# Six transformer layers as one stream of 96 tiles, with the MLP cut into pieces between the tiles

**Profiler page.** The page is one execution under the profiler, slowest core; times in us unless marked ns, Lnnn a source line. Parts: engine busy times, 40 slices in busy tenths (PEclk is TensorE's granted clock), DMA queues, the critical chain, the costliest instruction groups (busy, mean ns, idle before and its releaser), DMA issues. The chain is left out here.

```text
span 3940.4 us, 106843 instructions
## 1 busy us (share of the span) xinstructions
PE 2811.7 (71%) x40482; PEld 1837.8 (47%) x40483; DVE 3024.3 (77%) x5520; ACT 2885.5 (73%) x5591; POOL 790.9 (20%) x502
## 2 busy tenths in 40 slices
PE   5366665556655665688878887887788778877887
PEld 2144444444444444455545553555355545544554
DVE  5998989999899889677757766776677667757774
ACT  4999999999999999467646764676477657755764
POOL 0000000000000000143323322342334233423331
PEclk7565656666666666699989998998899999999998
DMA  0000000000000000122212221222122122212221
GB/s 24 3 7 7 8 7 8 8 7 7 7 7 7 7 7 4 49 54 58 60 45 48 58 65 33 55 57 63 39 54 56 54 50 54 57 48 53 56 54 62
DMA packets 92776, 138.95 MB, mean 35 GB/s; under 512 B 32672, under 2 KB 34976, under 8 KB 91168
## 3 DMA queue, kind: packets, MB, share of 16 engines
q1 hardware_dynamic: 92448, 134.54, 14.4%
HBM read 23.27 MB, written 1.05 MB: 6 GB/s over the span
## 5 line engine op out<-in xcount | busy, mean ns | idle before, releaser
L423 ACT ACTIVATE junk_act<-scores,points 128x1024 bf16<-128x1024 f32 x512 | 581.1, 1139 | 21.1 <-DVE points L500 21.1
L371 PE MATMUL ps<-q_stack,k_stack 72*128 72x128 bf16 x2048 | 402.7, 285 | 179.1 <-ACT exps_t_a L438 175.9
L358 PE MATMUL ps<-k_stack,q_stack 72*128 72x512 bf16 x512 | 226.3, 559 | 418.8 <-DMA k_stack<-k_parts 224.6
L1174 PE MATMUL ps<-w_qkv,x_tile 128*128 128x512 f32 x768 | 401.0, 649 | 143.1 <-DVEq L1532 71.4
L1394 ACT ACTIVATE exps_b<-ps,less_max,rnorm_q_scaled 128x64 f32<-128x64 f32 x1536 | 464.1, 440 | 27.3 <-DVE less_max L1548 24.1
L1128 POOL TENSOR_TENSOR k_cos<-k_normed,rotary_scaled 128x1024 f32<-128x1024 f32 x96 | 225.8, 2352 | 1153.3 <-DVE k_normed L1517 890.0
L373 PE MATMUL ps<-minus_ident,drops 128*128 128x128 bf16 x2048 | 405.9, 286 | 0.0
L371 PEld LDWEIGHTS ps<-q_stack,k_stack 72*128 72x128 bf16 x2048 | 271.4, 134 | 254.7 <-issue 239.7
L1544 DVE TENSOR_REDUCE max_b<-ps 128x16 f32<-128x1024 f32 x96 | 117.6, 1225 | 328.0 <-PE ps L1214 328.0
L438 ACT ACTIVATE exps_t_a<-ps 128x512 f32<-128x512 f32 x512 | 281.7, 589 | 94.6 <-PE ps L373 94.5
L1372 ACT ACTIVATE squares<-ps 128x1024 f32<-128x1024 f32 x192 | 196.5, 1024 | 190.4 <-PE ps L1174 163.9
(11 more groups left out here) (207 smaller groups left out, 6470.0 us busy)
## 6 DMA issues: line engine op xcount, KB each, us to landing
v_windows<-v_tok SPq DMA_DIRECT2D x1536, 64.0 KB
w_qkv<-b_wqkv SPq DMA_DIRECT2D x7, 1536.0 KB, 6.7
q_stack<-q_parts SPq DMA_DIRECT2D x288, 16.0 KB
k_stack<-k_parts SPq DMA_DIRECT2D x288, 16.0 KB
w_o<-b_wo SPq DMA_DIRECT2D x7, 512.0 KB, 3.5
w<-b_w SPq DMA_DIRECT2D x7, 341.0 KB, 3.1
w<-b_w SPq DMA_DIRECT2D x7, 192.0 KB, 3.0
x<-x_t SPq DMA_DIRECT2D x1, 1024.0 KB, 5.0
```

The costliest lines, as they stand in the source:

```text
L358: mm = nc.tensor.matmul(ps[:, BANK * (2 * (j % 2) + h):BANK * (2 * (j % 2) + h + 1)], qs[:, n % SLOTS, P * j:P * (j + 1)], ks[:, n % SLOTS ...
L371: nc.tensor.matmul(out, ks[:, n % SLOTS, P * c:P * (c + 1)], qs[:, n % SLOTS, P * j:P * (j + 1)], start=True, stop=False)
L423: nc.scalar.activation(junk_a[:, j % 2, :], S[:, g, j, :], ACT.Sign, bias=at, accum_out=cnt[:, g, k, j:j + 1]).then_inc(s_ct, 1)
L1174: mm = nc.tensor.matmul(ps[:, BANK * i:BANK * (i + 1)], xst[:, p1, :], w_qkv[:, BANK * i:BANK * (i + 1)], start=True, stop=True)
```

**Timings so far.**

| what | value |
|---|---|
| time, median of 3 runs (range) | 3947.71 us (3941.29 to 3948.36) |
| profiled execution, its own time / its span | 3942.18 us / 3940.4 us |
| granted TensorE clock, mean of the span | 0.805 |
| busy share PE / DVE / ACT / POOL | 71% / 77% / 73% / 20% |
| ACT exps of the local attention, L1394 | 464.1 us in 1536 instructions |
| DVE row maxima, L1544 | 117.6 us busy, 328.0 us idle before them, 96 times |
| ACT squares, L1372 | 196.5 us busy, 190.4 us idle before them |

**Computes.**

```python
for i in range(6):
    # 16 heads of 64; q and k normed, scaled, rotated; windows of 32 keys and the 32 before
    x = attn_layer(shift_tokens(x), Wqkv[i], q_scale[i], k_scale[i], Wo[i]) + x
    x = ffn_layer(shift_tokens(x), ln_g[i], ln_b[i], W1[i], b1[i], W2[i], b2[i]) + x

def ffn_layer(x, g, bln, W1, b1, W2, b2):
    mu = x.mean(-1); var = ((x - mu) ** 2).mean(-1)
    xn = (x - mu) / sqrt(var + 1e-05) * g + bln
    a, gate = split(xn @ W1 + b1)             # 341 channels each
    return a * gelu(gate) @ W2 + b2
```

**Modification.** One stream of tiles.

The loop over layers no longer drains the pipeline: tile 0 of a layer follows tile 15 of the layer before. Layer 0 and the last layer are written out, and layers 1 to 4 are a loop over 16 written-out periods. The MLP of a group of four tiles is spread over the five periods behind it: mean, variance, broadcast of the root and two of the three gate and up products in periods 4m+5 to 4m+7, the third and the down product in 4m+8. Its matmuls write to the two ring banks. The root of the variance, a Sqrt on ScalarE and a reciprocal over 128x512 before, becomes four more columns of the Newton steps that norm q and k, spread by a diagonal matrix and a matmul. VectorE does the rotary products of q ahead of the row maximum. The q, k and v weights are loaded in three parts, each once the layer's last tile has used it.

```diff
-                def period(l, t, p):                      # vector, before
-                    row_max(l, t, p)
-                    if within(t + 2):
-                        rotated_q(l, t + 2, p)
-                    if within(t - 1):
-                        added(l, t - 1)
-                    if within(t + 2):
-                        norms(l, t + 2, p)
-                        normed_k(l, t + 2)
...
-                    row_sums(l, t)
-                    if within(t + 2):
-                        scaled_q(l, t + 2, p)
-                    context(l, t)
+                def period(l, t):                         # vector, after
+                    j = t % 4
+                    m = group(l, t, 1 if j else 2)
+                    ahead = within(l, t + 2)
+                    if ahead:
+                        rotated_q(l, t + 2)
+                        read_q(l, t + 2)
+                    if j == 0 and m is not None:
+                        hidden(m, 2)
+                    if within(l, t):
+                        row_max(l, t)
+                    if ahead:
+                        rotated_q_sum(l, t + 2)
+                        squares_summed(l, t + 2)
...
+                        if j == 0:
+                            mlp_added(t, m)
+                        if j == 1:
+                            centred(m)
+                        if j == 2:
+                            variance_out(m)
+                        if j == 3:
+                            normed(m)
+                    if within(l, t - 1):
+                        added(l, t - 1)
+                    var = j == 2 and m is not None
...
+                    if ahead:
+                        norms(l, t + 2, NORMS if var else 2 * BH)
...
+                    if var:
+                        diagonal(m)
+                    if within(l, t):
+                        row_sums(l, t)
+                    if ahead:
+                        normed_k(l, t + 2)
+                        scaled_q(l, t + 2)
+                    if within(l, t):
+                        context(l, t)
+                    if j == 3 and m is not None:
+                        hidden(m, 0)
+                        hidden(m, 1)
+                def gate_up(m, c):                        # tensor
+                    o, n_ = CH[c]
+                    if c:
+                        pe.wait_ge(s_ge, 3 * m + c)
+                    nc.tensor.matmul(ring(0)[0:n_, :], w1[:, DI + o:DI + o + n_], xl[:], start=True, stop=True).then_inc(s_g, 1)
+                    if c:
+                        pe.wait_ge(s_h, 3 * m + c)
+                    nc.tensor.matmul(ring(1)[0:n_, :], w1[:, o:o + n_], xl[:], start=True, stop=True).then_inc(s_a, 1)
...
+                def period(l, t):                         # tensor
...
+                        scores(l, t)
+                    if j == 0 and m is not None:
+                        gate_up(m, 2)
...
+                            pe.wait_ge(s_ge, 3 * m + 3)
+                            pe.wait_ge(s_h, 3 * m + 3)
+                        turn_ctx(l, t - 1)
+                    if within(l, t + 3):
+                        project(l, t + 3, 0)
...
+                        (down, mean, variance, rstd_by_token)[j](m)
+                    if within(l, t - 1):
+                        project_out(l, t - 1)
...
+                            pe.wait_ge(side_free[0], m + 1 + side_free[1])
...
+                        turn_probs(l, t)
+                        probs_v(l, t)
...
+                        turn_q(l, t + 1)
+                        turn_k(l, t + 1)
...
+                        project_v(l, t + 2)
...
+                        project(l, t + 3, 1)
...
+                        gate_up(m, 0)
+                        gate_up(m, 1)
...
+                    if j == 0 and group(l, t, 1) is not None:      # scalar, end of a period
+                        shifted(l, t, group(l, t, 1))
+                    if j == 1 and m is not None:
+                        squared(m)
+                    if j == 3 and m is not None:
+                        gelu(m, 0)
+                        gelu(m, 1)
...
+                    if t == TILES - 4 and more:           # DMA issue, around v_windows(l, t + 2)
+                        sp.wait_ge(s_q, 2 * (TILES * l + TILES) - 1)
+                        sp.sem_inc(M["passed"], 1)
+                        weights_qk(l + 1, 0)
```

More of the change, by code:

```diff
@@ L978, in local_transformer @@
         s_o = sem("b_mlp_out")
-        s_fo = sem("b_layer_done")
-        tile_at = lambda t: (t // QT, (t % QT) * P)
+        s_fo = sem("b_mlp_added")
         ring = lambda i: ps[:, BANK * (4 + i % 2):BANK * (5 + i % 2)]
+        side = ring(1)
         CREDIT = 12
         V2_CREDIT = 768
+        ALL = DEPTH * TILES
+        DRAIN = 5
         V_, CT_, PT_, TQ_, TK_ = "v", "ctx turned", "probs turned", "q turned", "k turned"
         USES = [(V_, 0), (V_, 1), (TQ_, 0), (TK_, 0)]
-        for n_ in range(TILES + 1):
+        for n_ in range(ALL + 1):
@@ L991, in local_transformer @@
             in_period = ((CT_, n_ - 1), (PT_, n_), (TQ_, n_ + 1), (TK_, n_ + 1), (V_, n_ + 2))
-            USES += [(what, t) for what, t in in_period if 0 <= t < TILES]
+            USES += [(what, n) for what, n in in_period if 0 <= n < ALL]
         PLACE = {use: 2 * i for i, use in enumerate(USES)}
         FILLS = {use: 2 * i for i, use in enumerate(u for u in USES if u[0] != V_)}
-        def steady(table, step, what, t):
-            return table[what, t] if isinstance(t, int) else table[what, 5] + step * (t - 5)
@@ L1000, in emptied, with steady @@
[L1000 to L1006, removed]
+        def steady(table, step, what, l, t):
+            if isinstance(l, int):
+                return table[what, TILES * l + t]
+            return table[what, TILES + t] - step + step * l
+        def emptied(what, l, t, i):
+            return steady(PLACE, 10 * TILES, what, l, t) + i + 1 + CREDIT
@@ L1008, in local_transformer, with filled @@
+        def filled(what, l, t, i):
+            return steady(FILLS, 8 * TILES, what, l, t) + i + 1 + 2
         H2 = BD // 2
         N_STEPS, S_STEPS = 3 + 13 + 1, 3
[L1011 to L1036, removed]
+        def within(l, t):
+            return not isinstance(l, int) or 0 <= TILES * l + t < ALL
+        def group(l, t, behind):
+            m = G * l + t // 4 - behind
+            if isinstance(l, int) and not 0 <= m < G * DEPTH:
+                return None
+            return m
@@ new lines, in group_layer, with group_at, layers @@
+        def group_layer(l, t, behind):
+            return l + (t // 4 - behind) // G
+        def group_at(t, behind):
+            g = (t // 4 - behind) % G
+            return g * BANK // T, g * BANK % T
+        def layers(eng, prologue, period):
+            prologue()
+            for t in range(TILES):
+                period(0, t)
+            with eng.Fori(1, DEPTH - 1) as l:
+                for t in range(TILES):
+                    period(l, t)
+            for t in range(TILES + DRAIN):
+                period(DEPTH - 1, t)
@@ L1057, in weights_mlp, with v_windows @@
                 def weights_mlp(l):
[L1058 to L1065, removed]
+                    weights(l, w1[:], "b_w1", None, s_wf)
+                    sp.dma_start(w2[:], A["b_w2"][ds(l, 1)].rearrange("l p c n -> (l p) c n")).then_inc(s_wf, 16)
+                    weights(l, b1[:], "b_b1", None, s_wf)
+                    weights(l, vecs[:], "b_vecs", None, s_wf)
+                def v_windows(l, t):
+                    n, p = TILES * l + t, t % 2
                     sp.wait_ge(s_pv, n + 1)
                     sp.sem_inc(M["passed"], 1)
-                    sp.wait_ge(s_c, emptied(l, V_, t1, 1))
+                    sp.wait_ge(s_c, emptied(V_, l, t, 1))
                     for par in range(2):
@@ L1107, in _, with prologue @@
[L1107 to L1111, removed]
+                def prologue():
+                    for i in range(2):
+                        weights_qk(0, i)
+                    weights_v(0)
+                    weights_scales(0)
+                    weights_out(0)
+                    weights_mlp(0)
+                    sp.wait_ge(s_const, 3)
+                    v_windows(0, 0)
+                    v_windows(0, 1)
@@ new lines, in period @@
+                def period(l, t):
+                    more = within(l, TILES) and t < TILES
+                    later = not isinstance(l, int) or l > 0
+                    if t == 0 and later:
+                        sp.wait_ge(s_y, TILES * l)
+                        sp.sem_inc(M["passed"], 1)
+                        weights_out(l)
+                    if t == TILES - 4 and more:
+                        sp.wait_ge(s_q, 2 * (TILES * l + TILES) - 1)
+                        sp.sem_inc(M["passed"], 1)
+                        weights_qk(l + 1, 0)
+                    if within(l, t + 2):
+                        v_windows(l, t + 2)
```

(258 more changed lines are left out.)

459 lines of the change are left out of this document (170 added, 289 removed).

**Outcome.** Faster: a run takes 3.7% less time than it did.

| | before | after |
|---|---|---|
| time, median | 3944.91 us | 3802.34 us (3785.63 to 3805.8, 4 runs) |
| ratio | 1 | 0.963, 95% interval 0.960 to 0.9661 |
| span of the profiled execution | 3940.4 us | 3800.6 us |
| one inner layer, row maximum to row maximum | 375 to 379 us | 345 to 356 us |

What follows compares the result with a forecast made beforehand. TensorE was to become the limit, with a floor of 306 us a layer. Six layers of 330 us, 1980 us, plus about 45 for one fill and drain replace 2260 us: 3710 us, 8 times in 10 between 3640 and 3800.

Steps and rivals of the forecast that it cites:

- What set the tile before: Steady tile: VectorE is the loop, waiting 2.8 us of 18.8 us; rotary products fill that wait, giving a 17.6 us tile.
- The edges of the layers: About 76 us per layer of filling, draining and final MLP shrink to the MLP's own work where that cannot hide.
- the way to a slower kernel: MLP pieces stall in-order engines over two ring banks, 20 us a group; reloads 10 us a layer; near 4070 us, chance 0.03.
- The pieces of the MLP: Per group of four tiles, added table loads, gate and up matmuls and a waiting row maximum cost 10.5 us.
- a delayed row maximum: In each group, a row maximum waits behind the third gate and hidden product; included in the 10.5 us.
- 16 x 17.6 + 4 x 10.5 + 6 = 330 us: One layer: sixteen plain tiles, four groups' MLP additions, and 6 us for weight reloads that come just in time.

**Why the forecast of 3710 us had the right sign and was 92 us too low.**

The forecast was 235 us saved, with a range of 3640 to 3800 us; 143 us were saved, and the median of 3802 us lies 2 us above the range.

**What set the tile before: right.** The forecast read from the trace that VectorE set the 18.8 us tile and waited only 2.8 us in it, that the rotary products (1.23 and 1.28 us) would fit in that wait, and took 17.6 us for a plain tile after. With these products alone moved ahead in the kernel before, a tile took 17.7 us and the kernel 3864.9 us: 80 of the 143 us. In the changed kernel a plain tile takes 17.9 us.

**The edges of the layers: right in kind, but the order is a condition for it.** Each layer had 76 us beyond its sixteen tiles, and six fills and drains became one. On top of the new order the stream saves 63 us more (3864.9 to 3802.3). Without the new orders this stream saves nothing: the changed kernel with the rotary products and the q projection in their old places took 4008.7 us, 1.6% more than before (VectorE's sum of squares kept its new place), and with the rotary products alone put back 4251.5 us. The forecast added the two as if independent. It did name something of this kind as the way to a slower kernel, with 4070 us: MLP pieces and hand-overs over the ring stalling engines that work in order.

**The pieces of the MLP: right in kind, too dear in sum.** The forecast had 10.5 us a group: gate and up matmuls of 5.2 us mostly in the open, table loads of 2.6 us, a delayed row maximum, and a down product that mostly fits where TensorE waits. Without gates, Gelu and hidden products the kernel took 148 us less, 6.2 us a group, nearly the bare matmuls and a wait of 0.98 us for the last hidden product; the table loads are mostly hidden. The down product did not fit: in that kernel a period that held it had 2.0 us more of matmuls than one with a mean product (18.05 against 16.05 us), and TensorE waited as long as elsewhere. Together that is about 8 us a group in place of 10.5, an estimate, and by luck these 2 us a group covered part of what the next term lacked.

**The step that failed: the sum had no term for the code itself.** It took a layer as 16 x 17.6 + 4 x 10.5 + 6 = 330 us; it is 351 to 356 us in layers 1 to 3. The 17.6 us were derived from tiles that TensorE ran out of a loop of two periods, and in the stream all 96 tiles are written out. The trace shows 335 blocks of instructions fetched in place of 211, and TensorE standing in the middle of its matmuls until 1.2 to 1.7 us after a block has landed: 99 us over the six layers, 44 us before. Such a gap costs more than itself: a tile with one of 2.15 us took 21.60 us and the plain tile behind it 17.87 us, as its matmuls also ran at a granted clock of 0.92 in place of 1.00. That this is a cost and not a habit of the profile was shown in the kernel before: with nothing but TensorE's inner loop written out it took 90 us more, 1.5 us a tile, and these gaps grew to 110 us. The other half of this term is the branch back over a body of sixteen periods: with all six layers written out the changed kernel took 3755.3 us, 47 us less, 26 us of it in the three periods that hold a branch.

An estimate puts the terms together for a layer that ends with a branch: 282 us for sixteen plain tiles, 33 for the four groups, 24 for written-out code at 1.5 us a tile and 9 for the branch are 348 us, and 351 to 356 us are measured. It is no full account: the 1.5 us were measured in the other pipeline, and 21 of the 47 us have no cause shown.

The Trainium skill, page Runtime: NRT & Kernel Launch, section Instruction fetch mechanics, says that TensorE's instruction memory holds 128 KiB (2048 instructions) and is refilled in blocks of 16 KiB. The trace agrees on the blocks, 3.46 MB in 211 being 16.4 kB each, and fits the size: a loop body of two periods, about 1200 matmuls and weight loads, ran with 6 blocks fetched in 190 us, where straight code needed 25. The same section calls the crossing into a new block "mostly hidden"; for this kernel's small matmuls (128 with their weight loads in 1.6 us) the runs decide otherwise, with 1.5 us a tile. It also says that a taken branch to code that is not loaded breaks the prefetch, one reason why kernels prefer full unrolling; here both signs were measured, 90 us lost by writing out a loop of two periods and 47 us gained by writing out one of sixteen.

**The main cause** of the measured outcome is thus the pair: the rotary products of q moved into VectorE's wait for the scores (80 us by themselves), and, only together with them, the layers joined to one stream (63 us more). The stream gives back a good part of what the 76 us edges promised, since TensorE stands 55 us longer behind fetched blocks of its written-out code.

**What to carry to other kernels.**

Before layers are joined into a stream, find which engine's chain sets the steady tile and move its independent work into its own wait: this was 80 us for moving three instructions, and the stream without it was a loss. When pieces of another stage are put between tiles, look at what stands ahead of the instruction that frees a shared bank, on every engine's queue. And count code as a resource: here small matmuls out of a loop of about 1200 TensorE instructions were 90 us faster than the same written out, and a loop of about 10,400 was 47 us slower than none.

**What the hardware showed that was not expected.**

- Fetching code stopped TensorE for 0.8 to 3.3 us at a time in the changed kernel, also in the middle of a run of matmuls, and 54 of its gaps ended 1.2 to 1.7 us after a block had landed. In the kernel before, 126 more blocks cost 90 us, about 0.7 us a block.
- A wait of 3 us in nearly every tile came with slower matmuls: with VectorE's rotary products put back in the stream, the same 5208 matmuls of a layer took 339 us at a granted clock of 0.87, and 302 us at 0.95 in the changed kernel.
- After a branch back over a body of sixteen periods the engines are late together: at the end of layer 2 TensorE stood 3.3 us, VectorE 2.5 and ScalarE 2.0, and TensorE another 2.6 us soon after. The last period of a layer took 33.5 to 35.6 us with the branch and 23.5 to 28.1 us without.
